# Two-layer language-model tower: where eleven transposes run, and where a tile's state outputs stand in TensorE's order

**Trace summary.** The page is one execution under the profiler, slowest core; times in us unless marked ns, Lnnn a source line. Parts: engine busy times, 40 slices in busy tenths (PEclk is TensorE's granted clock), DMA queues, the critical chain, the costliest instruction groups (busy, mean ns, idle before and its releaser), DMA issues.

```text
span 575.7 us, 9089 instructions
## 1 busy us (share of the span) xinstructions
PE 565.9 (98%) x3390; PEld 501.8 (87%) x3390; DVE 425.2 (74%) x893; ACT 249.9 (43%) x432; POOL 160.2 (28%) x200
## 2 busy tenths in 40 slices
PE   9999999999999999999999999999999999999997
PEld 7888899899899899887888888888888888888786
DVE  3877677777677634877788798798788788779865
ACT  4655555555354432143443452453353353344343
POOL 6778877766762600000000000000000000000000
PEclk9999999999999999998999999999999999999999
DMA  6262211222210001130431341341242243133122
GB/s 194 83 223 90 83 56 56 69 70 65 75 55 20 20 19 55 38 92 1 129 110 35 113 123 43 93 129 39 90 128 58 73 128 92 39 109 110 38 73 76
DMA packets 27086, 45.88 MB, mean 80 GB/s; under 512 B 4000, under 2 KB 14368, under 8 KB 27040
## 3 DMA queue, kind: packets, MB, share of 16 engines
q1 hardware_dynamic: 22608, 36.09, 20.9%
q0 software_dynamic: 3072, 8.39, 4.9%
q10 hardware_dynamic: 1360, 0.79, 0.5%
HBM read 24.81 MB, written 20.45 MB: 79 GB/s over the span
## 4 chain that ended last, share of the span: by engine, by line
PE 90%; DVE 4%; DMA 2%; ACT 1%; issue 1%; POOL 0%; SPq 0%; POOLq 0%; DVEq 0%; ACTq 0%
PE up_ps L602 29%; PE up_ps L440 15%; PE st_ps L630 14%; PE st_ps L458 8%; PE xt_ps L582 6%; PE st_ps L403 3%; PE st_ps L469 3%; PE xt_ps L469 3%; PE xt_ps L394 3%; PE st_ps L411 2%; DMA raw<-b_n 1%; PE up_ps L547 1%; PE up_ps L411 1%; DVE xn L902 1%; DMA raw<-x_dram 1%
## 5 line engine op out<-in xcount | busy, mean ns | idle before, releaser
L602 PE MATMUL up_ps<-xT,w_ff 128*128 128x512 f32 x768 | 191.1, 395 | 3.2 <-DVE xT L919 2.0
L602 PEld LDWEIGHTS up_ps<-xT,w_ff 128*128 128x128 f32 x768 | 138.7, 188 | 30.4 <-issue 2.2
L832 ACT ACTIVATE work<-up_ps 128x512 f32<-128x512 f32 x96 | 57.1, 595 | 156.5 <-PE up_ps L602 156.5
L630 PEld LDWEIGHTS st_ps<-w_ff,hT 128*128 128x128 f32 x752 | 97.7, 188 | 5.2
L334 POOL TENSOR_SCALAR var_eps<-mv 128x4 f32<-128x4 f32 x32 | 7.5, 234 | 340.0 <-DVE mv L873 339.8
L630 PE MATMUL st_ps<-w_ff,hT 128*128 128x256 f32 x752 | 99.0, 281 | 0.0
L1079 DVE TENSOR_TENSOR work<-up_ps,work 128x512 f32<-128x512 f32 x96 | 65.4, 681 | 33.8 <-ACT work L832 33.7
L440 PE MATMUL up_ps<-xT,w 128*128 128x512 f32 x336 | 84.2, 399 | 0.0
L440 PEld LDWEIGHTS up_ps<-xT,w 128*128 128x128 f32 x336 | 61.3, 188 | 12.8
L326 POOL DMA_INDIRECT hres<-table,idx x64 | 66.2, 1034 | 19.4 <-issue 17.4
L1072 DVE TENSOR_TENSOR hT<-work,hT 128x512 fp32r<-128x512 f32 x96 | 65.5, 683 | 2.2 <-ACT hT L839 0.6
(11 more groups left out here) (101 smaller groups left out, 650.8 us busy)
## 6 DMA issues: line engine op xcount, KB each, us to landing
x_dram<-raw SPq DMA_DIRECT2D x60, 128.0 KB, 2.3
raw<-x_dram SPq DMA_DIRECT2D x15, 512.0 KB, 4.0
out<-hres SPq DMA_DIRECT2D x15, 512.0 KB, 4.9
bv_dram<-bv SPq DMA_DIRECT2D x16, 256.0 KB, 2.0
s_in<-bv_dram SPq DMA_DIRECT2D x16, 256.0 KB, 2.7
hres<-table,idx POOLq DMA_INDIRECT x64, 2.8
hres<-w_gate SPq DMA_DIRECT2D x1, 768.0 KB, 4.6
hres<-w_up SPq DMA_DIRECT2D x1, 768.0 KB, 7.0
```

What stands on the lines that cost most here:

```text
L602: mm = pe.matmul(up_ps[:, 2 * (m % 2) + side, :], w_gu[:, ws, k, c:c + P], xT[:, rs, k, :], start=n == 0, stop=n == KD * len(parts) - 1)
L630: mm = pe.matmul(dn_ps[:, r // 2, r % 2, :], hT[:, m % H_SLOTS, hs, c:c + P], w_dn[:, ws, m, :], start=m == 0 and r % 2 == 0 and n == 0, s ...
L832: act.activation(silu[:, m % 2, :], up_ps[:, 2 * (m % 2), :], ACT.Silu, scale=SCALE).then_inc(silu_set, 1)
```

**Starting point.**

| what | value |
|---|---|
| median of the runs | 576.28 us |
| the profiled execution: its own time, its span | 578.36 us, 575.7 us |
| TensorE matmul busy | 565.9 us (98%) |
| VectorE busy | 425.2 us (74%) |
| ScalarE busy | 249.9 us (43%) |
| GpSimd busy | 160.2 us (28%), nearly all in the first 200 us |
| VectorE busy from 80 to 120 us | 30.8 of 40 us |
| TensorE busy from 80 to 200 us | 120.0 of 120 us |
| granted clock, 250 to 275 us (all other stretches of the first 500 us: 1.00) | 0.93 |
| one gather of 128 rows, issue to landing | 2.8 us |
| four stores of blocks to DRAM, one load back, issue to landing of each | 2.3 us, 4.0 us |

**Task.**

```python
def layer(h):                        # h: 16 x 512 rows of 256, gathered from a table by token id
    x = layernorm(h)
    u = gelu(x @ W_u.T + b_u) * sigmoid(x @ W_g.T + b_g)
    uB = u @ Bm.T
    def step(s, uB_t):               # 512 steps, one after the other, for 16 sequences
        s = s @ A.T + uB_t
        return s, s @ Cm.T + D
    h = h + scan(step, zeros, uB)    # recurrent layer
    x = layernorm(h)
    gate, up = x @ wg.T, x @ wu.T    # hidden 768
    return h + (silu(gate) * up) @ wd.T
```

**Change tried.** Tiles 5 to 15 of the first loop are no longer transposed by TensorE: VectorE transposes their 32x32 blocks and a trip through DRAM orders them. They are normalized three tiles ahead, and their statistics are taken four tiles ahead. The two buffers of that trip, `xb` and `xw`, get space of their own; `bv` is reduced from two buffers to one. VectorE's and ScalarE's work has a new order in both loops. In the second loop the outputs of the true state of tile j+2 come near the end of tile j, where they came after the first product of the next tile.

```diff
+PE_TILES = 5
+        xb = sb("xb", [P, BLOCKS, KD, P], F32)
+        xw = sb("xw", [P, BLOCKS, KD, P], F32)
-        bv = sb("bv", [P, 2, COLS], F32, phase1)
-        raw = sb("raw", [P, 7, KD, DIM], F32, phase1)
+        bv = sb("bv", [P, COLS], F32, phase1)
+        raw = sb("raw", [P, 5, KD, DIM], F32, phase1)
...
         def on_pe(n):
-            return n <= TILES
+            return n < PE_TILES or n == TILES
...
             # sync engine, first loop
             for i in range(TILES):
+                if PE_TILES <= i + 3 < TILES:
+                    store_blocks(i + 3)
                 sp.wait_ge(bvcopy_set, i + 1)
-                sp.dma_start(bv_dram[i], bv[:, i % 2, :]).then_inc(bv_stored[i % 2], 16)
+                sp.dma_start(bv_dram[i], bv[:, :]).then_inc(bv_stored, 16)
+                if PE_TILES <= i + 3 < TILES:
+                    load_whole(i + 3)
...
                 # TensorE, first loop
                 inputs_of_state(i)
-                if i + 2 < TILES:
+                if i + 2 < PE_TILES:
                     transposes(i + 2)
                 if i < LAST:
                     ug(i + 1, 1)
...
                     # TensorE, second loop
                     gate_up(j, 0)
                     if j == 0:
                         true_outputs(2, EVEN, xt_ps[:, 0, :])
-                    elif j + 1 < LAST:
-                        pe.wait_ge(plo_set, j + 2)
-                        state_outputs(j + 1)
-                    elif j < LAST:
-                        pe.wait_ge(plo_set, j + 2)
-                        true_outputs(LAST, ODD, xt_ps[:, 0, :])
-                    if j > 0:
+                    else:
                         down(j - 1, KH - 2)
...
                     down(j, 1)
                     down(j, 2)
+                    if j + 2 < LAST:
+                        pe.wait_ge(plo_set, j + 3)
+                        state_outputs(j + 2)
+                    elif j + 2 == LAST:
+                        pe.wait_ge(plo_set, TILES)
+                        true_outputs(LAST, ODD, xt_ps[:, 0, :])
                     down(j, 3)
...
                 # ScalarE, first loop
-                v_hi(i, 1)
                 if i > 0:
                     s_hi(i - 1)
+                v_hi(i, 1)
...
                 # VectorE, first loop
                 gate(i, 1)
                 if i == 0:
                     rows_stats(2, range(0, 2))
+                else:
+                    s_lo(i - 1)
                 v_lo(i, 1)
-                if i > 0:
-                    s_lo(i - 1)
-                else:
+                if i == 0:
                     rows_stats(2, range(2, GROUPS))
                     aggregate(2)
-                if i + 2 < TILES:
+                if i + 2 < PE_TILES:
                     norm_apply(i + 2)
+                if PE_TILES < i + 3 < TILES:
+                    norm_apply(i + 3)
+                    to_blocks(i + 3)
                 if i < LAST:
                     gate(i + 1, 0)
-                if i + 3 < TILES:
-                    norm_stats(i + 3)
-                if FIRST_PIECE + FF_PARTS <= i < FIRST_PIECE + 2 * FF_PARTS:
-                    largest_lo(i - FIRST_PIECE - FF_PARTS)
+                if i == 0:
+                    norm_stats(3)
+                elif i == 1:
+                    norm_stats(4)
+                    norm_stats(5)
+                elif i + 4 < TILES:
+                    norm_stats(i + 4)
+                if i >= TILES - 3:
+                    for n in range(2):
+                        largest_lo(2 * (i - TILES + 3) + n)
                 if i < LAST:
                     v_lo(i + 1, 0)
                 if i + 2 <= LAG:
                     x_lo(i + 2)
+                if i + 3 == PE_TILES:
+                    norm_apply(i + 3)
+                    to_blocks(i + 3)
...
             # VectorE, second loop
             for j in range(TILES):
-                hid_mul(j, 0)
                 if j == 0:
                     true_rows(1, ODD, y_bank)
-                    true_rows(2, EVEN, xt_ps[:, 0, :])
                 elif j + 1 < LAST:
                     true_add(j + 1, ODD, xt_ps[:, :, 0:DIM])
...
+                hid_mul(j, 0)
+                if j == 0:
+                    true_rows(2, EVEN, xt_ps[:, 0, :])
-                if 0 < j < LAST:
+                if j < LAST:
                     norm_apply(TILES + j + 1)
                     to_blocks(TILES + j + 1)
                 for m in range(1, KH - 1):
                     hid_mul(j, m)
                     hid_lo(j, m - 1)
-                    if m == 1 and j == 0:
-                        norm_apply(TILES + 1)
-                        to_blocks(TILES + 1)
```

More of the change, by code:

```diff
@@ L105, in build @@
         phase1.close()
-        xb = raw[:, 0:2].rearrange("p n k d -> p (n k d)").rearrange("p (b k c) -> p b k c", k=KD, c=P)
-        xw = raw[:, 2:4].rearrange("p n k d -> p (n k d)").rearrange("p (a k c) -> p a k c", k=KD, c=P)
         s_in = sb("s_in", [P, 2, COLS], F32, phase2)
@@ L119, in build @@
         shared = hres[:, SHARED_TILES * GROUPS:STAGED_TILES * GROUPS, :].rearrange("p (n k) d -> p n k d", k=KD)
-        power_at = [shared[:, n] for n in range(4)] + [raw[:, n] for n in (2, 3, 4, 5, 6, 0, 1, 2, 3, 4, 5)]
+        power_at = [shared[:, n] for n in range(4)] + [raw[:, n] for n in (2, 3, 4, 0, 1, 2, 3, 4, 0, 2, 4)]
         flat = hres[:, STAGED_TILES * GROUPS:, :].rearrange("p b n -> p (b n)").bitcast(I32)
@@ L124, in build @@
         raw_dn = raw_ff[:, 4 * HIDDEN:].rearrange("p (k n) -> p k n", k=KH)
+        raw_b, raw_c = (hres[:, STAGED_TILES * GROUPS + n * KD:STAGED_TILES * GROUPS + (n + 1) * KD, :] for n in range(2))
         xt_ps = ctx.enter_context(nc.psum_tensor("xt_ps", [P, 2, COLS], F32))
@@ L137, in build @@
         xw_loaded = sem("xw_loaded")
-        bv_stored = [sem("bv_stored0"), sem("bv_stored1")]
+        bv_stored = sem("bv_stored")
         bv_loaded = [sem("bv_loaded0"), sem("bv_loaded1")]
@@ L223, in on_pe, with on_pe_to @@
         def on_pe(n):
-            return n <= TILES
+            return n < PE_TILES or n == TILES
+        def on_pe_to(n):
+            return min(n + 1, PE_TILES) + (n >= TILES)
         def moved_to(n):
-            return n - TILES
+            return n + 1 - on_pe_to(n)
         def x_rows(n, k):
@@ L244, in _, with load, store_blocks, load_whole @@
         def _(sp):
-            def load(n, w, loaded):
-                sp.dma_start(raw[:, n, :, :], w.rearrange("(k p) n -> p k n", p=P)).then_inc(loaded, 16)
+            def load(into, w, loaded):
+                sp.dma_start(into, w.rearrange("(k p) n -> p k n", p=P)).then_inc(loaded, 16)
+            def store_blocks(n):
+                sp.wait_ge(xb_set, moved_to(n))
+                if moved_to(n) > 1:
+                    sp.wait_ge(xw_loaded, 16 * (moved_to(n) - 1))
+                for a in range(BLOCKS):
+                    sp.dma_start(x_dram[:, :, a, :].rearrange("n j x -> j n x"),
+                                 xb[a * SQ:(a + 1) * SQ, :, :]).then_inc(xb_stored, 16)
+            def load_whole(n):
+                sp.wait_ge(xb_stored, 16 * BLOCKS * moved_to(n))
+                if not on_pe(n - 1):
+                    sp.wait_ge(xlo_set, 2 * n)
+                sp.dma_start(xw[:, :, :], x_dram.rearrange("(k b) j a x -> (b j) k (a x)", k=KD)).then_inc(xw_loaded, 16)
             def store_blocks(n):
@@ L264, in _ @@
             sp.dma_start(idx[:, :, :], x.rearrange("(g p j) -> p g j", p=P, j=CHUNK)).then_inc(ld_idx, 16)
-            load(0, a_t, ld_a)
-            load(6, b_n, ld_b)
-            load(2, wu, ld_u)
+            load(raw[:, 0], a_t, ld_a)
+            load(raw_b, b_n, ld_b)
+            load(raw[:, 2], wu, ld_u)
             sp.wait_ge(first_rows[LAST_GROUP], 16)
-            load(4, bm, ld_bt)
+            load(raw[:, 4], bm, ld_bt)
             sp.dma_start(d_row[:, :], d.partition_broadcast(P)).then_inc(ld_d, 16)
             sp.wait_ge(xn_set, 3)
+            sp.wait_ge(mix_done, 3)
+            sp.wait_ge(wlo_set, 1)
             sp.dma_start(raw_gu[:, :, 0], w_gate.rearrange("(k p) n -> p k n", p=P)).then_inc(ld_ff, 16)
@@ L277, in _ @@
             for i in range(TILES):
+                if PE_TILES <= i + 3 < TILES:
+                    store_blocks(i + 3)
                 sp.wait_ge(bvcopy_set, i + 1)
-                sp.dma_start(bv_dram[i], bv[:, i % 2, :]).then_inc(bv_stored[i % 2], 16)
+                sp.dma_start(bv_dram[i], bv[:, :]).then_inc(bv_stored, 16)
+                if PE_TILES <= i + 3 < TILES:
+                    load_whole(i + 3)
             def load_bv(i):
-                sp.wait_ge(bv_stored[i % 2], 16 * (i // 2 + 1))
+                sp.wait_ge(bv_stored, 16 * (i + 1))
                 sp.dma_start(s_in[:, i % 2, :], bv_dram[i]).then_inc(bv_loaded[i % 2], 16)
@@ L492, in _ @@
             pe.wait_ge(ld_b, 16)
-            small(up_ps[:, 0, :], raw[:, 6], raw[:, 0]).then_inc(mix_done, 1)
```

(26 more changed lines are left out.)

**After the run.** The edit saved 1.5% of the run time.

The kernel takes 567.36 us after the change (median of four runs, 566.69 to 569.13) against 576.25 us before: a ratio of 0.9849, 95% interval 0.9832 to 0.9865, 8.9 us less. The forecast was 565.7 us within 562.0 to 571.0.

A forecast was written before the change was run, and what follows sets the result against it. The prediction took TensorE to bound the kernel in both loops. From 576.3 us it took 9.7 us (transposes) and 3.5 us (second loop), added 2.5 us (start), giving 565.6 us; it predicted 565.7 us, between 562.0 and 571.0 us.

The forecast's parts named there:

- Eleven tiles give 9.7 us: First loop: eight transposes hold TensorE about 0.9 us of a 12.19 us tile; eleven tiles without them save 9.7 us.
- VectorE has room, at 95% of the shortened tile, and the trip through DRAM stays hidden: First loop: VectorE's 10.8 us a tile fits into 11.3 us; the DRAM trip of some 7 us has a whole tile.
- The start loses 2.5 us: First loop's start: VectorE waits about 3 us before tile 3's low part; TensorE loses perhaps 2 us, then 0.5 us more.
- The second loop gives 3.5 us: Second loop: TensorE's 2.03 us wait for the second tile's xT vanishes, with the clock's dip worth about 1.5 us.
- The sum, 565.7 us: Whole kernel: 576.3 - 9.7 - 3.5 + 2.5 = 565.6 us, predicted as 565.7 us.
- The strongest way to the other side: First loop: VectorE, with gathers also late, sets the pace at 12.6 us a tile, making 580 us; slower given 0.04.

**Why the prediction was right in direction and size, and which terms were not.**

The main cause of the 8.9 us is that eleven tiles' transposes left TensorE, the engine that set the pace. In the first loop TensorE was busy without a gap, and eight transposes held it for 0.9 us of a tile of 12.19 us; after the change a tile takes 11.29 us. With only the transposes of these tiles left out of the kernel before, and nothing in their place, a tile took 11.34 us and the kernel 566.31 us, 9.8 us less. With the first loop's change alone it took 569.0 us, 7.1 us less than before; with the second loop's new order alone 573.68 us, 2.4 us less. So the sum runs: about 9.7 us from eleven tiles, 4.4 us lost at the start of the first loop, about 2 us from the second loop, and about 1 us that lies outside the profiled span. That is 8.3 us of the 8.9; the rest is not accounted for.

- **Eleven tiles give 9.7 us.** Right: between TensorE's first and twelfth outputs of the local states stood the transposes of ten tiles, and this stretch became 8.9 us shorter; the eleventh tile's stood ahead of it. Reading the price from the time between neighbouring instructions (0.87 us for eight) and not from the mean of one (eight times 273 ns is 2.2 us) was what made it right, since matmuls overlap.
- **VectorE has room, at 95% of the shortened tile, and the trip through DRAM stays hidden.** Right, but closer than said: VectorE was busy 39.35 of 40 us between 80 and 120 us, 98%. Beside the 1.4 us of block transposes its own work became longer: the normalization took 468 ns a call instead of 419, the low part of v 860 ns instead of 724. TensorE's tile stayed at 11.29 us all the same.
- **The start loses 2.5 us.** This is the term that was mis-sized. The chain was the one forecast: VectorE waits for the gathers of tile 5 to take its statistics, only then makes the low part of tile 3, and TensorE waits for that. But it cost 4.4 us in the trace, and with GpSimd's additions moved out of the gathers' way the kernel took 561.62 us, 5.7 us less (5.1 us by the profiled spans). Two things were missing. The rows that the forecast read were those of one pass later, tile 5's statistics and tile 6's gathers: tile 5's last gather was issued until 47.5 us and tile 4's statistics ended at 45.95 us in the kernel before, and VectorE waited 3.75 us and not 3, TensorE 3.21 us and not 2. And TensorE's wait of 3.21 us was followed by a stretch at a granted clock of 0.55 to 0.59, in which a product of 2.95 us took 4.39 us. The Trainium skill, TensorE: Matmul & The Clock Gate, section "What's actually happening", describes a gate that sets the array's clock by how busy TensorE has lately been, with the two levels 2.4 and 1.2 GHz. The trace agrees in this: granted 1.00 ahead of the wait, 0.59 and 0.55 behind it, and 1.00 again from 58 us.
- **The second loop gives 3.5 us.** The mechanism was right (with the state outputs ahead of the product the transposed rows xT land in time, and no wait is left), the size was not: 2.4 us were measured alone, 1.6 us on top of the first loop's change. The wait of 2.03 us and the clock's dip came from a profiled execution whose span was 2.4 us above the median of others of the same kernel. With the second loop left as before, another trace shows 0.89 us and no dip. A second wait of 1.19 us in the last tile but one, which the sum had not counted, also went.
- **The sum, 565.7 us**, lies 1.7 us below the 567.36 us measured: about 1.9 us more lost at the start and 1.1 us less gained in the second loop, 3.0 us together. Most of the rest came back from a place that the forecast did not name, the 1 us outside the span. That the number came so close is in part luck.
- **The strongest way to the other side**, VectorE setting the pace at 12.6 us a tile with gathers late, did not come. The late gathers did, but only at the start: each later tile took 11.29 to 11.76 us.

A first explanation of the start, that it was enough to put the statistics of tile 5 behind the work that TensorE needs, fell: that kernel took 567.32 us. In the next pass VectorE waited 3.28 us for the gathers of tile 6 and TensorE 1.39 us, and a pass later VectorE waited 1.25 us for another result of GpSimd and TensorE 1.95 us. With GpSimd's additions two passes later the kernel took 561.62 us and TensorE had none of these waits, with VectorE just as busy. That edit both brings the rows earlier and takes the additions from beside VectorE's work; of the wait of 3.21 us, 2.76 us are the earlier rows, and for the later waits no run parts the two.

One thing stays open. The runs of the kernel before lie 2.5 to 3.4 us above their spans, those of the change 1.8. That is about 1 us of the 8.9. With the second loop's new order alone the distance stays at 2.6 to 3.1 us; with only the transposes of eleven tiles left out it is already 1.8 to 1.9 us. So it goes with TensorE's transposes, and no run here says why.

**What to carry to other kernels.**

When work leaves the engine that sets the pace, price it by the distance between the instructions around it, and look first at the start of the pipeline: working one tile further ahead needs the data a tile earlier, and whatever stands between the loads on their queue (here additions on GpSimd) can then set when the pipeline fills. Here a wait that moved when its instruction was moved had a late source, and moving the source removed it. And compare a profiled execution with the spans of other runs before taking a wait's size from it.

**What the runs showed of the hardware.**

VectorE's normalization of 256 columns took 404 ns in the middle case before the change and 524 ns after it (up to 831 ns), both between 60 and 125 us. In the timeline the longest, four calls in 3.07 us, run beside GpSimd's additions:

```profile
69.89 2.97 POOL L372 TENSOR_TENSOR hres<-hres,d_row 128x256 f32<-128x256 f32 x4
69.94 3.07 DVE L930 TENSOR_SCALAR xn<-hres,mv,rstd 128x256 f32<-128x256 f32 x4 [1.25 <-POOL rstd L364]
```

The same four calls take 1.37 us beside gathers (64.01 us in the same trace). The subtraction that makes the low part of v, which reads two SBUF tensors, took 1.14 to 1.27 us beside the additions (81.20 and 93.22 us) and 0.66 to 0.69 us without them. The statistics, with one input, take 1.41 us beside the additions (49.52 us) as against 1.39 us without, and the block transposes 669 to 715 ns throughout.

The Trainium skill, GPSIMD Engine Reference, section "Specifications", says that GpSimd shares its SBUF interfaces with VectorE and contends with those VectorE instructions that have two SBUF inputs or run in a two-port mode. The subtraction and the statistics agree; the normalization is slowed as well, and no row tells which mode it runs in.

TensorE's granted clock stayed at 1.00 behind waits of 0.89 us (first loop's change alone) and 1.39 us (statistics moved), and fell behind waits of 1.95 us (to 0.56, statistics moved), 2.03 us (to 0.50, the kernel before) and 3.21 us (to 0.55, the whole change).
